# K/V projections of the context one quad later, first norm's rows and queries later, and Wg loaded amid cross-attention

**Profile.** How to read it: one execution, slowest core, us unless ns; L and a number is a source line. 1 busy time by engine, 2 the same in 40 slices (tenths; PEclk the granted TensorE clock), 3 DMA queues, 4 the chain that set the end, 5 groups by cost and what they waited for, 6 DMA issues and landing times.

```text
span 1080.5 us, 12113 instructions; the slowest of 8 cores (1067.6 to 1080.5 us)
## 1 busy us (share of the span) xinstructions
PE 776.0 (72%) x4468; PEld 407.8 (38%) x4468; DVE 303.4 (28%) x821; ACT 248.6 (23%) x533; POOL 230.9 (21%) x215
## 2 busy tenths in 40 slices
PE   5988999994878798988875545554555544555987
PEld 3666877672445354465321111111111111112344
DVE  5144675654464465142110000000000000000004
ACT  2545565562226354030100000000000000000103
POOL 4035565654342588010000000000000000001001
PEclk9999999988899899999888676777676867678967
DMA  9699999999639311199999999999999999999941
GB/s 285 198 318 320 347 337 323 316 326 309 189 121 359 117 50 48 60 321 315 355 340 347 346 346 348 341 351 344 347 343 352 340 345 349 345 349 334 318 169 39
DMA packets 60746, 308.20 MB, mean 285 GB/s; under 512 B 7232, under 2 KB 7616, under 8 KB 52112
## 3 DMA queue, kind: packets, MB, share of 16 engines
q1 hardware_dynamic: 42672, 270.73, 73.8%
q10 hardware_dynamic: 18016, 36.70, 11.0%
HBM read 266.51 MB, written 40.89 MB: 285 GB/s over the span
## 4 chain that ended last, share of the span: by engine, by line
PE 25%; another core or an unknown queue 16%; DMA 6%; SPq 3%; DVE 2%; issue 1%; ACT 0%; ACTq 0%; DVEq 0%
PE d_ps_u L1736 13%; PE d_ps_p L1770 7%; DMA keep<-in_e_W 6%; SPq L1700 3%; PE d_ps_y L1778 1%; DVE ctx L1890 1%; DVE ctx L1909 1%; PE d_ps_t L1748 1%; PE d_ps_q L1829 1%; PE d_ps_q L1754 0%; PE d_ps_u L1816 0%; PE d_ps_t L1823 0%; PE d_ps_u L1840 0%; PE d_ps_p L1857 0%
## 5 line engine op out<-in xcount | busy, mean ns | idle before, releaser
L728 POOL TENSOR_SCALAR a_sc<-a_sc,a_inv 128x512 f32<-128x512 f32 x61 | 96.5, 1583 | 102.1 <-DVE a_inv L636 95.5
L2068 POOL TENSOR_TENSOR tok<-tok,first_wg 128x512 f32<-128x512 f32 x4 | 4.9, 1266 | 527.8 <-DMA first_wg<-in_c_bo 527.8
L1890 DVE COPY ctx<-d_ps_u 128x512 f32<-128x512 f32 x16 | 11.1, 692 | 333.7 <-PE d_ps_u L1736 333.7
L2005 ACT ACTIVATE ctx<-d_ps_u 128x512 f32<-128x512 f32 x16 | 9.6, 598 | 301.2 <-PE d_ps_u L1736 301.2
L1736 PE MATMUL d_ps_u<-first_wg,first_hT 128*32 128x512 f32 x256 | 43.3, 838 | 39.3 <-DMA first_wg<-in_e_Wg 39.3
L1770 PE MATMUL d_ps_p<-keep,ctx 128*32 128x512 f32 x256 | 44.3, 845 | 36.7 <-DMA keep<-in_e_W 35.0
L1736 PE MATMUL d_ps_u<-next_wg,first_hT 128*32 128x512 f32 x256 | 42.0, 815 | 39.4 <-DMA next_wg<-in_e_Wg 39.4
L1770 PE MATMUL d_ps_p<-first_w,ctx 128*32 128x512 f32 x256 | 45.6, 878 | 31.1 <-DMA first_w<-in_e_W 27.8
L1736 PE MATMUL d_ps_u<-first_w,first_hT 128*32 128x512 f32 x256 | 40.2, 785 | 29.8 <-DMA first_w<-in_e_W 28.6
L646 DVE COPY a_pt<-a_ps_t 128x512 f32<-128x512 f32 x64 | 44.1, 689 | 57.1 <-PE a_ps_t L295 56.3
L470 ACT ACTIVATE a_stage_q<-rows_sums 128x640 f32<-128x640 f32 x64 | 45.1, 704 | 64.3 <-PE rows_sums L314 61.8
(11 more groups left out here) (247 smaller groups left out, 1372.7 us busy)
## 6 DMA issues: line engine op xcount, KB each, us to landing
first_w<-in_e_W SPq DMA_DIRECT2D x15, 4096.0 KB, 66.6
first_wg<-in_e_Wg SPq DMA_DIRECT2D x8, 4096.0 KB, 66.4
next_w<-in_e_W SPq DMA_DIRECT2D x7, 4096.0 KB, 66.8
next_wg<-in_e_Wg SPq DMA_DIRECT2D x7, 4096.0 KB, 66.6
keep<-in_e_W SPq DMA_DIRECT2D x6, 4096.0 KB, 66.9
a_rq<-band_q ACTq DMA_DIRECT2D x32, 512.0 KB, 12.0
a_rk<-band_k ACTq DMA_DIRECT2D x16, 1024.0 KB, 12.8
band_q<-a_stage_q SPq DMA_DIRECT2D x60, 272.0 KB, 9.4
```

The costliest lines, as they stand in the source:

```text
L728: pool.tensor_scalar(sc[i % SC][:, :], sc[i % SC][:, :], inv[:, i:i + 1], None, ALU.mult).then_inc(sem["a_normed"], 1)
```

**Starting point.**

| | before |
|---|---|
| median of 3 runs (lowest to highest) | 1091.92 us (1089.35 to 1135.49) |
| the profiled execution's own time | 1082.27 us |
| its span on the slowest core | 1080.5 us |
| TensorE busy, share of the span | 776.0 us, 72% |
| DMA, mean over the span | 285 GB/s |

**Reference program.**

```python
q, k, v = heads(x @ Wq + bq), heads(x @ Wk + bk), heads(x @ Wv + bv)
pos_emb = dist_emb[l - r + 511]
scores = (q @ k^T + einsum('bhld,lrd->bhlr', q, pos_emb) + einsum('bhrd,lrd->bhlr', k, pos_emb)) / sqrt(32)
x = layernorm(x + layernorm(softmax(scores) @ v @ Wo + bo + x))
# cross-attention, 16 heads of 64, K and V from ctx_1024
x = layernorm(x + softmax(causal(q @ K^T / 8)) @ V @ Wo + bo)
# slots: 16 slot queries attend to x, then one expert for each slot
u, g = silu(h @ W1[e] + b1[e]), silu(h @ Wg[e] + bg[e]);  o = o + (u * g) @ W2[e] + b2[e]
x = layernorm(x + mha(x, o, o))
```

**Patch.** The context's K and V of quad g are projected in quad g, where they were projected in quad g - 1, so those of quad 0 leave the run-up and those of quad 3 come into the last quad. Their stores move by a quad as well, and the loads that wait behind the last reads (slot weights, constants, rows of x) stand at the end of the last quad in place of its start. The rows' matmuls begin at step 12 of the last quad in place of step 8 and in another order; five of them stand in the run-out, where one stood before. The queries spread over steps 0 to 3 of the run-out; the filler matmuls there are gone. Wg of expert 0 is loaded behind the second pair of cross-attention and its Wo behind the fourth. Three of five semaphore clears, each with a barrier, are left out; the semaphores are cleared at the two others.

```diff
--- before.py
+++ after.py
@@ -42,13 +42,13 @@
 READ_LEADS = (6, 5, 4)
 GROUPS = 4
 
-ROWS_AT = {-8: [0, 1, 2], -7: [3], -6: [4], -5: [5], -4: [6, 7, 8, 9], -3: [10], 0: [11]}
+ROWS_AT = {-4: [0, 1, 2, 3], -3: [4], -2: [5], -1: [6], 0: [7], 3: [8, 9], 4: [10, 11]}
 ROWS_DONE = 3
-QUERIES_AT, SPREAD_AT = {1: [0, 1], 2: [2, 3]}, 4
+QUERIES_AT, SPREAD_AT = {0: [0], 1: [1], 2: [2], 3: [3]}, 4
 LAST_BY_POOL = 4 * NT - 3
 X_AT, X_DONE = {0: [0], 1: [1], 2: [2]}, 3
 
-KV_AT = [[4, 4, 5, 6, 7, 7, 8, 9, 10, 10, 11, 12, 13, 13, 14, 15], list(range(NT)), list(range(NT)),
+KV_AT = [list(range(NT)), list(range(NT)), list(range(NT)),
          [0, 1, 2, 3, 4, 4, 5, 6, 7, 7, 8, 9, 10, 10, 11, 12]]
 
 STACKS = [(0, 0), (0, 1), (0, 2), (0, 3), (1, 0), (1, 1), (1, 2), (1, 3), (2, 0), (2, 1), (3, 0), (3, 1), (2, 2), (2, 3),
@@ -197,13 +197,12 @@
                 for h in range(HQ):
                     if (g, h) == (QUADS - 1, 0):
                         load_output_weights()
+                    if inside(g):
+                        store_kv(g, h)
+                    if inside(g + 1):
+                        write(g + 1, (j + 1) % 4, h)
+                    if (g, h) == (QUADS - 1, HQ - 1):
                         load_behind_reads()
-                    if (g, h) == (-1, 0):
-                        write(0, (j + 1) % 4, 0)
-                        store_kv(0, 0)
-                    elif inside(g + 1):
-                        store_kv(g + 1, h)
-                        write(g + 1, (j + 1) % 4, h)
 
             def load_output_weights():
 
@@ -277,11 +276,6 @@
                                    is_transpose=True, start=False, stop=(r == T4 - 1))
                 mm.then_inc(sem["a_score"], 1)
 
-            def drain_fill():
-
-                pe.wait_ge(sem["a_summed"], NT * QUADS)
-                pe.matmul(ps_s[1][:, 0:256], ident[:, :], rows_wo[:, 0, 0:256], start=True, stop=True)
-
             def turn(g, i):
 
                 n = NT * g + i
@@ -404,10 +398,11 @@
 
             def project_rows(n):
 
-                t, k = n % T4, n // T4
+                t, k = (n % 3, n // 3) if n < 9 else (3, n - 9)
                 if n == 0:
                     pe.wait_ge(sem["na_wo_in"], 16)
                     pe.wait_ge(sem["a_k_staged"], NT * QUADS)
+                if n == 9:
                     pe.wait_ge(sem["a_kv_out"], 4 * QUADS)
                 if t == 0:
                     pe.wait_ge(sem["a_cx_out"], 2 * (k + 1))
@@ -436,16 +431,14 @@
                         context(g - 1, (j - 1) % 4, 1)
                     if i == CX_AT[0] and inside(g):
                         context(g, j, 0)
-                    if inside(g + 1):
+                    if inside(g):
                         for m in range(NT):
-                            if KV_AT[(j + 1) % 4][m] == i:
-                                project_kv(g + 1, (j + 1) % 4, m)
+                            if KV_AT[j][m] == i:
+                                project_kv(g, j, m)
                     if i >= LAG_A and inside(g):
                         turn(g, i - LAG_A)
                     elif i < LAG_A and inside(g - 1):
                         turn(g - 1, NT + i - LAG_A)
-                    if g == QUADS and i <= LAG_A:
-                        drain_fill()
 
             pe.wait_ge(sem["a_wq_in"], 16)
             steps(quad)
@@ -541,12 +534,12 @@
             def quad(g, j):
                 for i in range(NT):
                     for n in range(4):
-                        last = KV_AT[(j + 1) % 4][4 * n + 3] + 1
-                        if last == i and inside(g + 1):
-                            kv_out(g + 1, (j + 1) % 4, n)
                         last = KV_AT[j][4 * n + 3] + 1
-                        if last == i + NT and inside(g):
+                        if last == i and inside(g):
                             kv_out(g, j, n)
+                        last = KV_AT[(j - 1) % 4][4 * n + 3] + 1
+                        if last == i + NT and inside(g - 1):
+                            kv_out(g - 1, (j - 1) % 4, n)
                     if i in HI_AT and inside(g + 2):
                         high(g + 2, (j + 2) % 4, HI_AT.index(i))
                     if (g, i) == (-2, HI_AT[1]):
@@ -825,8 +818,7 @@
             for n in range(2):
                 sp.dma_start(ready[f"k{n}"], dr["b_k"](n)).then_inc(sem[f"b_k_in{n}"], 16)
                 sp.dma_start(ready[f"v{n}"], dr["b_v"](n)).then_inc(sem[f"b_v_in{n}"], 16)
-            for w in ("w1", "wg"):
-                sp.dma_start(first[w], dr[w](0)).then_inc(sem[f"d_{w}_in0"], 16)
+            sp.dma_start(first["w1"], dr["w1"](0)).then_inc(sem["d_w1_in0"], 16)
 
         @block.tensor
         def _(pe):
@@ -1084,12 +1076,15 @@
                 sp.dma_start(v[n % 2][:, :, :].rearrange("p t n -> p (t n)"), dr["b_v"](n))\
                     .then_inc(sem[f"b_v_in{n % 2}"], 16)
 
-            sp.dma_start(kept(keep, 0, 2), dr["nb_wo"]).then_inc(sem["f_w_in"], 16)
             for n in range(PAIRS):
                 if inside(n + 2):
                     load_k(n + 2)
                 if n >= 2:
                     load_v(n)
+                if n == 1:
+                    sp.dma_start(first["wg"], dr["wg"](0)).then_inc(sem["d_wg_in0"], 16)
+                if n == 3:
+                    sp.dma_start(kept(keep, 0, 2), dr["nb_wo"]).then_inc(sem["f_w_in"], 16)
             sp.wait_ge(sem["b_q_ready"], PAIRS)
             settle()
             for i, n in ((2, "d_wv"), (3, "d_wo")):
@@ -2122,15 +2117,17 @@
 
 def program(nc, t, out):
 
-    shared = {}
+    shared, used = {}, []
     dr = views(nc, t, out)
 
-    def run(phase, names, *more, last=()):
+    def run(phase, names, *more, last=(), clear=False):
         sems = {n: nc.alloc_semaphore(n) for n in names}
         phase(nc, dr, {**sems, **shared}, *more)
-        sems.update({n: shared.pop(n) for n in last})
-        nc.clear_and_free_semaphores(list(sems.values()))
-        nc.all_engine_barrier(sem_only=True)
+        used.extend([*sems.values(), *(shared.pop(n) for n in last)])
+        if clear:
+            nc.clear_and_free_semaphores(used)
+            used.clear()
+            nc.all_engine_barrier(sem_only=True)
 
     with ExitStack() as whole:
         def tiles(ctx, prefix, shapes):
@@ -2155,11 +2152,11 @@
             first_q = pairs.enter_context(nc.psum_tensor("first_q", [P, 512], F32))
             run(first_norm, NA_SEMS, keep, ctx1, tok, tokT, ready, first, next_w1, slot_cols, fold_cb, rows_sums, first_q,
                 last=NEXT_SEMS)
-            run(cross_attention, B_SEMS, keep, tokT, ready, first, next_w1, sums, first_q, last=PAIR_SEMS)
+            run(cross_attention, B_SEMS, keep, tokT, ready, first, next_w1, sums, first_q, last=PAIR_SEMS, clear=True)
         next_wg = tiles(whole, "", {"next_wg": [P, K4, F]})["next_wg"]
         run(second_norm_and_slots, F_SEMS, keep, ctx1, tok, tokT, first, next_w1, next_wg, fold_cb, sums, last=SLOT_SEMS)
         banks.close()
-        run(experts_and_tokens, D_SEMS, keep, ctx1, tok, tokT, first, next_w1, next_wg, last=FIRST_SEMS)
+        run(experts_and_tokens, D_SEMS, keep, ctx1, tok, tokT, first, next_w1, next_wg, last=FIRST_SEMS, clear=True)
 
 def kernel(**inputs):
     import numpy as np
```

**Outcome.** Faster: a run takes 1.1% less time than it did.

The changed kernel takes 1079.57 us in the median of 16 runs, the kernel before 1091.85 us in 16 of its own. The ratio is 0.9894 with a 95% interval of 0.9861 to 0.9928: 1.1% faster, about 12 us. Each median is over all runs, while a ratio leaves out those in which one die of the chip ran at a lower clock and longer than the other, as happens in some runs of either kernel, so a ratio is not the quotient of two medians. Both sides' runs scatter by more than 12 us from run to run, so the cause is looked for in the profiled executions, core by core.

The account below looks back on a forecast made before the run. The prediction took banded self-attention's DMA traffic, TensorE's waits at its end and in cross-attention, then expert weight streaming as bounds. Gains of 7 + 5 + 9 + 1 = 22 us gave 1070 us, range 1057 to 1085.

Parts of the forecast that it names:

- cross-attention's load order: Cross-attention: the third pair's K queues behind W1, Wg and Wo; loading Wg and Wo later removes TensorE's wait, 9 us gained.
- The run-up: Before the first score: moving the first quad's K and V projections out uses idle DMA share, 7 of 9.6 us gained.
- The end of self-attention: Last quad: rows' matmuls behind the scores leave the last head only its band, about 9 us earlier; 5 us taken.
- Late loads: End of self-attention: slot weights and x load behind the last K/V projection, so queries may wait; lowers that gain to 5 us.
- Barriers: Whole kernel: fewer semaphore clears and barriers, priced by no profile row, get an allowance of 1 us gained.
- The other side: Whole kernel: projections give back their saving, late loads hold queries and first norm, Wg delays later K and V; near 1094 us.

**Why the prediction was right in direction and too large.**

**The main cause: cross-attention's load order, right and rightly sized.** The prediction said that the K of the third pair queues behind W1, Wg and Wo, and that 9 us of TensorE's wait and slow restart go with the new order. Before, that K landed 19.7 us after its issue and TensorE began its scores just then, at 360.66 us; in the changed kernel no K takes more than 7.2 us on any core. One name in it was wrong: W1 had landed at 340.1 us, before this K was issued at 340.87, and only Wg and Wo, 6 MB, stood ahead of it. Cross-attention fell from 116.0 to 107.5 us in the mean of the cores, by 8.5 us, while the mean span over the runs fell by 11.1 us. With this edit alone in the kernel before, cross-attention took 107.2 us, the mean span over the runs fell by 8.8 us and the time by 0.8% (0.35 to 1.3%); with it undone in the changed kernel, cross-attention took 116.5 us again and 6.0 of the 11.1 us were gone. The Trainium skill, "DMA: Bandwidth & Descriptors", under "Queues, rings and completion order", states that on each DMA engine descriptors are consumed in ring order; this trace agrees, since a 256 KB read issued behind Wg and Wo on the same queue landed at 360.6 us, right after Wo at 360.0, and took 19.7 us where others took as little as 2.5.

**The run-up: right, 5.9 us for 7.** The prediction priced the first quad's K and V projections, taken out of the run-up, by the DMA share that lay idle from 20 to 60 us, and took 7 of 9.6 us. The first score moved from 59.8 to 53.9 us in the mean of the cores, and it came at 53.4 to 54.2 us in every kernel with the projections late and at 59.8 to 60.8 in every one without. No run moved the projections alone, so what this is worth to the whole is not separated from the rest. The idle share did not vanish: it went from 0.28 and 0.20 to 0.24 and 0.07 on the slowest core, where the first score moved by 3.5 us.

**The end of self-attention: the step that failed.** The prediction said that with the rows' matmuls behind the scores "the last head waits for its band alone", about 9 us earlier, less 4 for loads that come late, and took 5 us of gain. From the first score to first norm the kernel lost 3.7 us (0.4 in the scores, 3.3 in the run-out), so this term was off by 8.7 us, most of the 10 us or so that were missing from the sum of 22. Three things stood in the way:

- The wait for Wo lay largely in the shadow of the bands. With the rows' matmuls alone moved in the kernel before, TensorE no longer waited 10.9 us for Wo and waited 8.2 us more for the bands. The scores shortened by 5.2 us: 2.7 us of wait, the rest rows' matmuls, which came back in the run-out (2.4 us on the six cores at full clock there). The mean span over the runs shortened by 3.3 us, give or take 2.
- The K/V projections brought a wait of their own into the last quad. The accumulator is emptied into one of two buffers, each free only once its store has landed, and the stores came too late (one took 17.6 us to land, with the DMA share at 1.01 meanwhile): 6.3 us of TensorE's time in the mean of the cores. The prediction counted these projections as engine time and traffic, and gave them no wait. A third buffer in the changed kernel took that wait to 4.0 us, the scores from 242.3 to 239.2 us, and the kernel to 1068.3 us in four runs, 0.9815 of the kernel before.
- The run-out grew from 14.0 to 17.3 us. Little of that is the work that moved into it, which the prediction had set to nothing: on the two cores that kept TensorE's full clock the run-out took 14.4 and 14.5 us, for 13.9 before, since the fillers (1.4 us when put back) and most of a wait of 2.1 us at the barrier went as the rows came. The other six cores ran part of it at the lower clock and took 16.2 to 20.4 us. The prediction had no term for the clock there. Late loads were the lesser evil that it took them for: the queries waited 0.6 to 2.2 us for the slots' weights.

**Barriers.** The allowance of 1 us for three semaphore clears and barriers left out was neither borne out nor refuted: between self-attention and first norm TensorE's wait fell from 2.1 to 0.4 us on the slowest core, but to 1.2 us with the rows moved alone and every barrier kept, and no run took the barriers alone.

**The other side.** The prediction's strongest way to no gain, that the projections give back in the quads what they save in the run-up, is in part what happened to the self-attention: 5.9 us gained and 3.7 lost, the latter by the waits and the clock told above. That Wg would hold up later K and V did not happen: cross-attention kept its 8.5 us.

**What stays open.** The load order is the larger part of the gain, and how much the rest adds is known only roughly. The change without its load order is worth 0.6% of the time (0.2 to 1.0%) and 5.1 us of the mean span; added to the load order alone it is worth 2.4 us (1069.3 to 1066.9). The load order alone gave 0.8% and the whole change 1.1%, with intervals that overlap. The self-attention's balance of 5.9 us gained and 3.7 lost fits the lower of these figures, but it comes from one execution of each kernel.

**What to carry to other kernels.**

Ask of a small load on the critical path what was issued ahead of it on its queue and has not landed: 6 MB that nobody needed yet cost 8.5 us, and moving two loads gave most of the gain. A wait behind which another one stands is worth only the difference of the two (10.9 us taken out, 8.2 back at the bands), so when a wait is taken out of a stretch in which the DMA engines are busy throughout, look which transfer the next instruction needs and when it lands. Work that moves into such a stretch brings its buffers' round trips along: price the landing of its stores, not only its bytes. And before a difference of a few us is read from the spans of two executions, compare each with the other runs of its kernel: here the kernel before and the changed one with its load order undone differed by 0.5 us in one execution each, and by 5.1 us in the means of their runs.

**What the runs showed of the hardware.**

TensorE's granted clock fell in the run-out where TensorE had hardly paused. Here are the 45 us before the last score and then the two halves of the run-out: core 1 before, core 1 after and core 3 after:

```profile
250.90:295.90 45.00, 27.57 (x138) 16.75 (x138) 17.26 (x45) 8.16 (x20) 15.26 (x10) 0.81 0.82 243
295.90:302.80 6.90, 6.66 (x49) 5.48 (x48) 3.86 (x11) 3.48 (x7) 4.12 (x4) 1.00 0.01 2
302.80:309.70 6.90, 4.53 (x34) 2.28 (x33) 2.69 (x5) 0.00 (x0) 0.00 (x0) 1.00 0.00 0
```

```profile
256.90:301.90 45.00, 38.49 (x239) 27.30 (x237) 21.00 (x53) 13.20 (x30) 18.83 (x13) 0.96 0.69 233
301.90:310.80 8.90, 8.01 (x50) 6.79 (x49) 3.73 (x11) 3.47 (x7) 0.00 (x0) 0.85 0.87 309
310.80:319.60 8.80, 8.39 (x33) 3.58 (x32) 2.87 (x5) 0.07 (x1) 3.71 (x3) 0.77 0.03 10
```

```profile
250.70:295.70 45.00, 35.13 (x197) 25.78 (x197) 16.38 (x41) 10.26 (x24) 14.93 (x10) 0.85 0.71 196
295.70:302.90 7.20, 6.42 (x47) 5.13 (x46) 3.71 (x11) 3.47 (x7) 0.00 (x0) 1.00 0.95 291
302.90:310.10 7.20, 6.79 (x37) 3.09 (x36) 2.79 (x6) 0.08 (x1) 3.49 (x3) 1.00 0.29 103
```

At a granted clock of 1.00, the 2.4 GHz level, the changed run-out takes 14.4 us (core 3); where part of it runs at the 1.2 GHz level, up to 20.4 us (core 0, mean granted clock 0.75). In the changed kernel two cores kept the clock and six lost it, with the same instructions; before, one of eight lost it (core 0, 15.1 us for 13.9). Core 1 had paused less than core 3 before its run-out (38.49 us busy for 35.13), but that is no rule: with the fillers back, core 3 had been busy for 37.17 us and kept the clock, core 5 for 36.45 and lost it. The Trainium skill, "TensorE: Matmul & The Clock Gate", under "What's actually happening", says that the default state is the throttled one and activity releases it. The slow restart after the wait of 8.06 us in cross-attention before agrees: the granted clock was 0.50 from 360 to 365 us, and the first scores took 1.65 us there, and 0.93 us without the wait. The run-out does not: on core 1 TensorE was busy for 8.39 of 8.80 us at a clock of 0.77, with no wait over 0.81 us in the whole run-out. What lowers it there, no run here shows.
